# The offset stage of a deformable convolution in supersteps of 32 rows, with one store for each kind of coefficients

## The chip, the cores and the metric

One NeuronCore of a Trainium2 chip runs the whole program: TensorE (PE), VectorE (DVE), ScalarE (ACT), GpSimd (POOL), and SyncE (SP), from whose queue every DMA of this kernel is issued. The metric is the device time of one execution in microseconds (us), the median of several runs.

## The reference, cut to what matters

Four residual layers follow one another on a batch of 8 images of 32 channels and 128 x 128 pixels, each on the normalised result of the one before. The change concerns the second layer, a deformable 3 x 3 convolution:

```python
x = x + _L0_conv_ref(_gn(x), ...)      # depthwise convolution, weights made from the image
x = x + _L1_conv_ref(_gn(x), ...)      # deformable convolution
x = x + _L2_conv_ref(_gn(x), ...)      # wavelet, two convolutions, gelu, inverse wavelet
x = x + _L3_conv_ref(_gn(x), ...)      # convolution of signs, prelu, skip
...
off = conv2d(x, w_off, b_off, pad=1, dil=1)     # 18 offsets at each pixel, 3 x 3 taps
off = jnp.clip(off, -1.0, 1.0)
...
samp = gather(y0, x0) * w00 + gather(y0, x0 + 1) * w01 + gather(y0 + 1, x0) * w10 + gather(y0 + 1, x0 + 1) * w11
out = jnp.einsum('bckhw,ock->bohw', samp, w_def.reshape(w_def.shape[0], C, K * K)) + b_def
```

Since the offsets are clipped to one pixel, the kernel needs no gather: a sample is a sum of the image and its differences in y, in x and in both, shifted by whole pixels, each times the positive or negative part of an offset or a product of two.

## The kernel before

The batch is worked on in two groups of four images (`Fori` over `g`, L487 on SP and its like on the other engines); 4 images x 32 channels fill the 128 partitions. In each group the layers run one after the other. The second layer has two stages.

**The offset stage** makes the offsets of the whole group and writes them to DRAM, in 8 chunks of 16 rows (`QROWS`), each of two steps, so 16 steps. For a chunk `q`:

- ACT normalises 18 rows into one of two tiles `xq` (`normalised_rows`, L874). POOL makes three differences of it (L743 to L748: `E`, `D`, `F`), eight rows at a time, and SP stores the tile and the differences in four DMAs (`store_images`, L502) into `padded_images`.
- PE convolves (`offset_conv`, L1087) into PSUM banks 0 to 3, one bank for each image; the 128 partitions of a bank are four row groups of 4 rows x 32 channels of offsets. ACT copies the banks into `ofb` (`offsets`, L900).
- A step `i` takes two of the images, `u = i % 2`. DVE clips (L1424). ACT makes the positive and negative parts (L889, L890: `halves`) and the first bf16 term (L891); DVE subtracts it (L1429, the rest), ACT makes the second term (L895), DVE the third (L1434, the low). PE swaps the partitions of the offsets (`swap_offsets`, L1098), DVE multiplies the halves by the swapped offsets (L1443) and adds the two products (L1447, the sum); the sums are split into three terms in the same way. Step `i` clips and splits its offsets while it multiplies and splits the products of step `i - 1`.
- SP stores what a step made: the three terms of the offsets (`store_splits` with `s == 0`, L513, into `offset_splits`), those of the products (`s == 1`, L513, into `product_splits`) and the halves (`store_halves`, L520, into `offset_halves`). Each goes out in four DMAs, one for each row group of 32 partitions, since the four row groups of a chunk follow one another in a row of pixels of the DRAM tensor.

The order on SP is written out by hand in `store_chunks` (L523). A tile of halves or terms is used again two steps later, so ACT waits at L886 to L889 for the stores of step `i - 2` (`stk_stored`, `halves_stored`).

**The deform stage** runs over 16 tiles of 8 rows. SP loads the terms (L588), the coefficients out of `offset_halves` (`load_coefficients`, L576, each row to 32 partitions) and the images and differences (L564, L568). PE spreads the terms over the partitions (L1135), DVE and POOL multiply with the shifted images (L1499, L761), and PE sums all products in fp32 (L1161). It begins when all stores of the offset stage have landed (L551 to L557).

## Time and profile before

| | us |
|---|---|
| median of 3 runs | 4532.06 (4531.17 to 4535.05) |
| profiled execution, its own time | 4529.08 |
| its span, first to last instruction | 4526.9 |
| PE busy | 3669.6 (81%) |
| DVE busy | 3272.9 (72%) |
| POOL busy | 2193.7 (48%) |
| ACT busy | 806.6 (18%) |
| share of 16 DMA engines | 59.6% |

Busy times are sums over one execution. The stages have different limits, so a stage is read from its own stretch of the trace. The offset stage of the first group lies at about 330 to 600 us of the span, that of the second at about 2547 to 2818; the deform stages follow them, to about 1666 and 3888. In the names of the trace, `arena` is the one buffer from which all tiles of the stages are cut, and `ps` is PSUM.

### The profile page before, as it was taken

How to read it: one execution, taken by the hardware profiler on the slowest of the kernel's cores; microseconds unless marked ns; L12 is line 12 of the kernel's file. 1: busy time of each engine (PE TensorE's matmuls, PEld its weight loads, DVE VectorE, ACT ScalarE, POOL GpSimd, SP SyncE). 2: the span in 40 equal slices, each digit the busy share in tenths (PEclk: the TensorE clock that was granted, in tenths of full speed). 3: DMA queues.
4: the chain of work that ended last, by engine and by line, in shares of the span. 5: the costliest groups of instructions: out<-in, count | busy, mean ns of one | idle time of the engine just before them, and what ended most of it. 6: DMA issues, size and time to landing. Idle time of an engine off the chain costs nothing.

```text
span 4526.9 us, 77111 instructions
## 1 busy us (share of the span) xinstructions
PE 3669.6 (81%) x23969; PEld 1169.4 (26%) x23997; DVE 3272.9 (72%) x3216; ACT 806.6 (18%) x854; POOL 2193.7 (48%) x1158
## 2 busy tenths in 40 slices
PE   2675469999999977997649643999999999599957
PEld 1232212222222213433213321222222222144422
DVE  3675668888888875777338665888888888577663
ACT  1435410000000012111333443000000000211213
POOL 3135347777778752221002442778777877422100
PEclk9787779999999988998769876999999999799978
DMA  2007789999999962000540376999999999511016
GB/s 97 3 0 243 231 255 321 310 311 318 315 316 314 314 234 72 22 22 0 137 139 0 106 229 206 310 311 319 314 309 316 315 313 313 175 32 27 5 37 165
DMA packets 284532, 879.91 MB, mean 194 GB/s; under 512 B 50776, under 2 KB 83616, under 8 KB 283424
## 3 DMA queue, kind: packets, MB, share of 16 engines
q1 hardware_dynamic: 284448, 878.85, 59.6%
q8 instruction: 46, 0.75, 0.1%
q14 instruction: 38, 0.31, 0.0%
HBM read 696.52 MB, written 153.41 MB: 188 GB/s over the span
## 4 chain that ended last, share of the span: by engine, by line
PE 67%; issue 9%; DVE 7%; SPq 7%; DMA 4%; POOL 3%; ACT 2%; DVEq 1%; ACTq 0%; POOLq 0%
PE ps L1161 27%; PE ps L1135 17%; PE ps L1204 12%; PE ps L1072 3%; PE ps L1245 3%; SPq L513 2%; DVE arena L1405 2%; PE ps L1248 1%; DVE X L1573 1%; PE ps L1171 1%; SPq L502 1%; POOL X L725 1%; DMA arena<-padded_images 1%; SPq L622 1%; SPq L520 1%
## 5 line engine op out<-in xcount | busy, mean ns | idle before, releaser
L1499 DVE SCALAR_TENSOR_TENSOR arena<-ps,arena 128x1024 f32<-128x1024 f32 x1536 | 1791.8, 1218 | 283.3 <-PE ps L1135 229.8
L761 POOL TENSOR_TENSOR arena<-arena 128x1024 f32<-128x1024 f32 x768 | 1664.8, 2187 | 558.0 <-PE ps L1161 340.5
L1161 PE MATMUL ps<-arena,wq 128*32 128x512 f32 (+1 forms) x10752 | 1318.7, 601 | 0.0
L1135 PE MATMUL ps<-arena,sel 108*128 108x512 bf16 (+1 forms) x3072 | 840.7, 384 | 54.2 <-DMA arena<-product_splits 35.2
L1135 PEld LDWEIGHTS ps<-arena,sel 108*128 108x128 bf16 (+1 forms) x3072 | 205.6, 97 | 956.4 <-DVE arena L1499 567.4
L1204 PE MATMUL ps<-arena,conv1T 128*128 128x512 f32 x768 | 351.5, 620 | 120.2 <-POOL arena L448 98.9
L1161 PEld LDWEIGHTS ps<-arena,wq 128*32 128x32 f32 (+1 forms) x10752 | 272.1, 109 | 674.4 <-issue 622.3
L939 ACT ACTIVATE arena<-ps 128x512 f32<-128x512 f32 x128 | 76.5, 598 | 2070.7 <-PE ps L1161 2070.7
L1204 PE MATMUL ps<-arena,conv2T 128*128 x768 | 351.5, 618 | 29.1 <-DVE arena L1540 29.1
L1087 PE MATMUL ps<-arena,woffT 32*32 32x512 f32 x4608 | 191.6, 713 | 169.9 <-ACT arena L874 165.3
L1072 PE MATMUL ps<-arena 128*128 128x512 f32 x640 | 295.9, 622 | 39.0 <-POOL X L725 31.3
L443 POOL TENSOR_TENSOR arena<-arena 128x576 f32<-128x576 f32 x32 | 47.8, 1494 | 506.0 <-DVE arena L443 495.7
L1573 DVE TENSOR_TENSOR X<-ps,X 32x512 f32 x256 | 273.3, 1068 | 10.4 <-PE ps L1227 6.3
L725 POOL TENSOR_TENSOR X<-arena 128x1024 f32 x32 | 85.6, 2675 | 318.0 <-DVE arena L1410 318.0
L1204 PEld LDWEIGHTS ps<-arena,conv1T 128*128 128x128 f32 x768 | 152.4, 200 | 318.5 <-issue 292.2
L1204 PEld LDWEIGHTS ps<-arena,conv2T 128*128 128x128 f32 x768 | 151.7, 199 | 226.4 <-issue 226.4
L1340 DVE BATCH_NORM_STATS2 bnst<-X (+1 forms) x256 | 161.4, 680 | 55.5 <-POOL X L725 31.6
L1245 PE MATMUL ps<-arena,w3S 96*32 96x512 bf16 x2304 | 153.8, 416 | 58.8 <-DMA arena<-arena 49.0
L743 POOL TENSOR_TENSOR arena<-arena 128x1188 f32<-128x1188 f32 x32 | 86.7, 2710 | 234.7 <-ACT arena L874 230.4
L1599 DVE SCALAR_TENSOR_TENSOR arena<-arena,vec 128x1024 f32<-128x1024 f32 x32 | 41.1, 1285 | 205.3 <-ACT arena L996 205.3
L1443 DVE SCALAR_TENSOR_TENSOR arena<-ps,arena 128x1024 f32<-128x1024 f32 x64 | 75.4, 1220 | 145.9 <-PE ps L1098 145.9
L1072 PEld LDWEIGHTS ps<-arena 128*128 128x128 f32 x640 | 125.0, 198 | 208.5 <-issue 165.6
(163 smaller groups left out, 2613.4 us busy)
## 6 DMA issues: line engine op xcount, KB each, us to landing
arena<-offset_halves SPq DMA_DIRECT2D x768, 512.0 KB, 6.9
arena<-padded_images SPq DMA_DIRECT2D x1024, 164.8 KB, 5.0
padded_images<-arena SPq DMA_DIRECT2D x128, 528.0 KB, 4.3
arena<-padded_images SPq DMA_DIRECT2D x128, 494.2 KB, 5.8
arena<-arena SPq DMA_DIRECT2D x192, 146.1 KB, 3.2
offset_splits<-arena SPq DMA_DIRECT2D x128, 192.0 KB, 3.9
arena<-corners SPq DMA_DIRECT2D x128, 148.5 KB, 2.8
corners<-arena SPq DMA_DIRECT2D x64, 264.0 KB, 2.6
```

Of the source, the lines that this page charges most:

```text
L513: sy.dma_start(placed(dst, [[3 * GP * HW, places], [HW, 3 * GP], [1, BANK]]), src)\
L725: po.tensor_tensor(X[:, ds(i * R0 + PADR, R0), :], y[u], r[u], ALU.add).then_inc(x0_done, 1)
L761: po.tensor_tensor(A[x % NA], cf[t % NCF], window(1 + kind, b, tap), ALU.mult)\
L1072: last = nc.tensor.matmul(rows(banks(2 * u + h)), diag[:, t, :], xt[u][:, a:a + 4, 1 + t % 3:1 + t % 3 + W], start=t == 0, stop=t == PE_TA ...
L1087: last = nc.tensor.matmul(rows(banks(b)[C * j:C * j + C]), woffT[lo:lo + C, t, :], xq[x][lo:lo + C, a:a + 4, 1 + t % 3:1 + t % 3 + W], sta ...
L1135: last = nc.tensor.matmul(banks(2 * (n % RING) + h), sel[0:k_rows, tap, b % GP, :], st[kind][e][0:k_rows, PX1 * h:PX1 * h + PX1], start=Tr ...
L1161: last = nc.tensor.matmul(rows(banks(6 + b % 2))[C * q:C * q + C], weights, source, start=of_unit < 2, stop=of_unit >= NITEMS // GB - 2)
L1204: last = nc.tensor.matmul(banks(k).rearrange("p (h t) -> p h t", t=T2), weights[:, y, k, :], source[:, k, ds(y, R2) if conv == 0 else ds(R ...
L1245: nc.tensor.matmul(rows(banks(2 * h + n)[C * b:C * b + C]), w3S[0:3 * C, term, ky, :], sgnk[u][b][0:3 * C, at + ky:at + ky + 4, 0:W], star ...
L1340: nc.vector.bn_stats(bnst[:, ds(c, 1), :].rearrange("p a b -> p (a b)"), X[:, ds(c * 4 + PADR, 4), :].rearrange("p h w -> p (h w)")).then_ ...
L1499: stt(out=A[x % NA], in0=rows(banks(2 * (n % RING), 2)), scalar=0.0, in1=window(1 + kind, b, tap), op0=ALU.max, op1=ALU.mult).then_inc(dve ...
L1573: last = nc.vector.tensor_tensor(dst, banks(4 + 2 * u + par)[C * k:C * k + C, :].rearrange("p (h t) -> p h t", t=T2), dst, ALU.add)
```

## The change

Two chunks form a superstep of 32 rows, four of the tiles of 8 rows that the deform stage works on. A row group of 32 partitions (a column of tiles) now takes rows of one such tile: chunk `q` of a superstep takes the first or the second 4 rows of each of the four tiles. The three DRAM tensors are laid out by tile, so that the 128 partitions of a store have one distance, and each kind goes out in one DMA in place of four. The images are stored as before. A convolution reads from both tiles `xq` of its superstep, so there are three such tiles, all three are normalised ahead of the loop, and the tile of chunk `k + 3` is normalised after the second step of chunk `k` in place of the first. The loops of the stage are written out. The stores of the last rows of `E` and `F` move to the end of the stage, and POOL waits for its own last addition before it clears the edges of the tiles. The loads of the deform stage read the same rows from the new places.

```diff
-    stk_d = nc.dram_tensor("offset_splits", [GB // GP, C, 3, GP, HW], bf16, kind="Internal").ap()
-
-    stz_d = nc.dram_tensor("product_splits", [GB // GP, C // 4, 3, GP, HW], bf16, kind="Internal").ap()
-
-    cf_d = nc.dram_tensor("offset_halves", [GB // GP, C // 2, 2, GP, HW], fp32, kind="Internal").ap()
+    stk_d = nc.dram_tensor("offset_splits", [GB // GP, N0, C, 3, GP, PX0], bf16, kind="Internal").ap()
+
+    stz_d = nc.dram_tensor("product_splits", [GB // GP, N0, C // 4, 3, GP, PX0], bf16, kind="Internal").ap()
+
+    cf_d = nc.dram_tensor("offset_halves", [GB // GP, N0, C // 2, 2, GP, PX0], fp32, kind="Internal").ap()
...
-        xq = [take(QROWS + 2, LW) for _ in range(2)]
+        xq = [take(QROWS + 2, LW) for _ in range(3)]
...
-        STK0 = 16 * 4
-        HLV0 = 16 * 4
+        STK0 = 16
+        HLV0 = 16
...
-                def store_images(i, x, u):
+                def store_images(i):
+                    x, u = i // 2 % 3, i % 2
...
-                def store_splits(s, i, u):
+
+                def store_splits(s, i):
+                    n, h, u = i // 4, i // 2 % 2, i % 2
                     sy.wait_ge(lo_ready[s], 1 + g * N0 + i + 1)
-                    for j in range(4):
-                        px = ds((i - u) * PX0 + BANK * j, BANK)
-                        if s == 0:
-                            src, dst, places = terms[0][u][C * j:C * j + C], stk_d[u, 0:1, 0, 0, px], C
-                        else:
-                            src, dst, places = terms[1][u][C * j + 1:C * j + C:4], stz_d[u, 0:1, 0, 0, px], C // 4
-                        sy.dma_start(placed(dst, [[3 * GP * HW, places], [HW, 3 * GP], [1, BANK]]), src)\
-                          .then_inc(stk_stored[s][u], 16)
-
-                def store_halves(i, u):
+                    src, dst = terms[s][u], (stk_d, stz_d)[s][u, 4 * n, 0:1, 0, 0, BANK * h:BANK * h + BANK]
+                    if s:
+                        src = src[1:P:4]
+                    sy.dma_start(placed(dst, [[3 * GP * PX0, P // 4 if s else P], [PX0, 3 * GP], [1, BANK]]), src)\
+                      .then_inc(stk_stored[s][u], 16)
+
+                def store_halves(i):
+                    n, h, u = i // 4, i // 2 % 2, i % 2
                     hold(sy, halves_multiplied, 2 + g * N0 + i + 1)
-                    for j in range(4):
-                        dst = cf_d[u, 0:1, 0, 0, ds((i - u) * PX0 + BANK * j, BANK)]
-                        sy.dma_start(placed(dst, [[2 * GP * HW, C // 2], [HW, 2 * GP], [1, BANK]]),
-                                     halves[u][C * j:C * j + C:2]).then_inc(halves_stored[u], 16)
-
-                def store_chunks(q, x, ahead, before):
-                    if before:
-                        store_halves(2 * q - 1, 1)
-                    if ahead:
-                        store_images(2 * q + 2, 1 - x, 0)
-                    store_splits(0, 2 * q, 0)
-                    if before:
-                        store_splits(1, 2 * q - 1, 1)
-                    store_halves(2 * q, 0)
-                    if ahead:
-                        store_images(2 * q + 3, 1 - x, 1)
-                    store_splits(0, 2 * q + 1, 1)
-                    store_splits(1, 2 * q, 0)
-
-                store_images(0, 0, 0)
...
+                    dst = cf_d[u, 4 * n, 0:1, 0, 0, BANK * h:BANK * h + BANK]
+                    sy.dma_start(placed(dst, [[2 * GP * PX0, P // 2], [PX0, 2 * GP], [1, BANK]]),
+                                 halves[u][0:P:2]).then_inc(halves_stored[u], 16)
+
+                store_images(0)
+                store_images(1)
+                for i in range(N0 + 1):
+                    if i + 2 < N0:
+                        store_images(i + 2)
+                    if i:
+                        store_halves(i - 1)
+                    if i < N0:
+                        store_splits(0, i)
+                    if i:
+                        store_splits(1, i - 1)
                 for k, tile in ((2, E[1]), (3, F[1])):
                     n = LW if k == 2 else LW - 1
                     sy.dma_start(img_d[k, :, (H + 1) * LW:(H + 1) * LW + n], tile[:, R0 * LW:R0 * LW + n])\
                       .then_inc(last_rows_stored, 16)
-                store_chunks(NQ - 1, 1, False, True)
...
-                    src = cf_d[b // GP, 2 * s, 0:1, b % GP, ds(i * PX0, PX0)]
+                    src = cf_d[b // GP, ds(i, 1), 2 * s, 0, b % GP, 0:PX0]
                     sy.dma_start(cf[n % NCF].rearrange("p h w -> p (h w)"),
-                                 placed(src, [[0, C], [GP * HW, PARTS], [1, PX0]])).then_inc(cf_loaded[n % NCF], 16)
+                                 placed(src, [[0, C], [GP * PX0, PARTS], [1, PX0]])).then_inc(cf_loaded[n % NCF], 16)
...
-                            for s, lo, many, step, src in ((0, 0, 6, 4, stk_d[e, 1:2, 0, 0, ds(i * PX0, PX0)]),
-                                                           (0, VE_ROWS, 12, 2, stk_d[e, 0:1, 0, 0, ds(i * PX0, PX0)]),
-                                                           (1, 0, 6, 1, stz_d[e, 0:1, 0, 0, ds(i * PX0, PX0)])):
+                            for s, lo, many, step, src in ((0, 0, 6, 4, stk_d[e, ds(i, 1), 1, 0, 0, 0:PX0]),
+                                                           (0, VE_ROWS, 12, 2, stk_d[e, ds(i, 1), 0, 0, 0, 0:PX0]),
+                                                           (1, 0, 6, 1, stz_d[e, ds(i, 1), 0, 0, 0, 0:PX0])):
                                 sy.dma_start(st[s][e][lo:lo + 3 * GP * many],
-                                             placed(src, [[step * 3 * GP * HW, many], [HW, 3 * GP], [1, PX0]]))\
+                                             placed(src, [[step * 3 * GP * PX0, many], [PX0, 3 * GP], [1, PX0]]))\
...
-                for x in range(2):
+                hold(po, x0_done, 2 + N0 * (g + 1))
+                for x in range(3):
...
-                with po.Fori(0, NQ // 2) as j:
-                    for x in range(2):
-                        flat = xq[x].rearrange("p h w -> p (h w)")
-                        q = 2 * j + x
...
+                for q in range(NQ):
+                    flat = xq[q % 3].rearrange("p h w -> p (h w)")
+                    po.wait_ge(xt1_ready, g * NQ + q + 1)
+                    for u in range(2):
...
-                def normalised_rows(n, x, first):
-
-                    if not first:
-                        ac.wait_ge(off_conv, g * N0 + 2 * n)
+
+                def normalised_rows(n):
+
+                    if n > 2:
+                        ac.wait_ge(off_conv, 2 + g * N0 + 2 * ((n - 3) // 2 * 2 + 2))
                         for u in range(2):
-                            ac.wait_ge(imgs_stored[u], IMG0 * (g * NQ + n))
-                    ac.activation(xq[x][:, :, 2:W + 2], X[:, ds(n * QROWS + PADR - 1, QROWS + 2), :], ACT.Identity,
-                                  bias=nmr[:, 0:1], scale=rstd[:, 0:1]).then_inc(xt1_ready, 1)
+                            ac.wait_ge(imgs_stored[u], IMG0 * (g * NQ + n - 1))
+                    ac.activation(xq[n % 3][:, :, 2:W + 2], X[:, n * QROWS + PADR - 1:n * QROWS + PADR + QROWS + 1, :],
+                                  ACT.Identity, bias=nmr[:, 0:1], scale=rstd[:, 0:1]).then_inc(xt1_ready, 1)
...
-                for x in range(2):
-                    normalised_rows(x, x, True)
+                for n in range(3):
+                    normalised_rows(n)
...
-                def offset_step(i, k, u, before, ahead=None):
-
+                def offset_step(i):
+
+                    k, u = i // 2, i % 2
...
-                    if ahead is not None:
-                        normalised_rows(*ahead, False)
-
-                offset_step(0, 0, 0, None)
-                offset_step(1, 0, 1, 0)
-                with ac.Fori(0, NQ // 2 - 1) as j:
-                    for x in (1, 0):
-                        n = 2 * j + 2 - x
-                        offset_step(2 * n, n, 0, n - 1, (n + 1, 1 - x))
-                        offset_step(2 * n + 1, n, 1, n)
-                offset_step(N0 - 2, NQ - 1, 0, NQ - 2)
-                offset_step(N0 - 1, NQ - 1, 1, NQ - 1)
+                    if u and k + 3 < NQ:
+                        normalised_rows(k + 3)
+
+                for i in range(N0):
+                    offset_step(i)
...
-                def offset_conv(q, x, taps):
+                def offset_conv(q, taps):
                     if taps[0] == 0:
-                        pe.wait_ge(xt1_ready, g * NQ + q + 1)
+                        pe.wait_ge(xt1_ready, g * NQ + q // 2 * 2 + 2)
                         hold(pe, off_biased, 2 + g * N0 + 2 * q)
                     for t in taps:
                         for j in range(4):
-                            a = t // 3 + 4 * j
+                            x = (q // 2 * 2 + j // 2) % 3
+                            a = R0 * (j % 2) + R1 * (q % 2) + t // 3
...
-                EARLY = range(5)
-                LATE = range(5, TAPS)
-
-                offset_conv(0, 0, range(TAPS))
-                offset_conv(1, 1, EARLY)
-                swap_offsets(0, 0)
-                offset_conv(1, 1, LATE)
-                with pe.Fori(0, NQ // 2 - 1) as j:
-                    for x in (1, 0):
-                        q = 2 * j + 2 - x
+                offset_conv(0, range(TAPS))
+                for q in range(NQ):
+                    if q:
                         swap_offsets(2 * q - 1, 1)
-                        offset_conv(q + 1, 1 - x, EARLY)
-                        swap_offsets(2 * q, 0)
-                        offset_conv(q + 1, 1 - x, LATE)
-                swap_offsets(N0 - 3, 1)
-                swap_offsets(N0 - 2, 0)
+                    if q + 1 < NQ:
+                        offset_conv(q + 1, range(5))
+                    swap_offsets(2 * q, 0)
+                    if q + 1 < NQ:
+                        offset_conv(q + 1, range(5, TAPS))
```

## Rows read from the trace of the kernel before

**Rows 1.** The chain by line, one chunk of the offset stage (442 to 474.4).

```profile
by line: issue 31.9%; SPq L513 22.7%; DMA padded_images<-arena 15.8%; SPq L502 13.3%; SPq L520 8.3%; ACT arena L874 7.1%; POOL arena L748 6.7%; POOL arena L743 0.6%; POOL arena L745 0.4%; SPq L496 0.3%; SPq L506 0.3%; ACTq L874 0.2%; SPq L4
```

**Rows 2.** SP's timeline, one step; start, length, store, count.

```profile
448.81 2.97 SPq L502 DMA_DIRECT2D padded_images<-arena  x4
452.06 4.45 SPq L513 DMA_DIRECT2D offset_splits<-arena  x4
456.81 3.59 SPq L513 DMA_DIRECT2D product_splits<-arena  x4
460.77 2.92 SPq L520 DMA_DIRECT2D offset_halves<-arena  x4
```

**Rows 3.** Windows: stage start, one chunk, deform stage of the first group.

```profile
core 0: us, PE busy (x) PEld busy (x) DVE busy (x) ACT busy (x) POOL busy (x), PEclk, DMA share, GB/s
345.00:376.00 31.00, 15.13 (x298) 6.73 (x300) 23.46 (x20) 21.03 (x21) 15.44 (x7) 0.80 0.82 288
442.00:474.40 32.40, 15.14 (x302) 6.77 (x306) 18.82 (x16) 15.96 (x15) 14.43 (x7) 0.76 0.71 227
605.00:1666.00 1061.00, 1052.48 (x7152) 246.66 (x7152) 928.60 (x828) 37.67 (x63) 832.49 (x384) 0.99 0.93 311
```

**Rows 4.** Waits of ACT in the offset stage: total, times, longest.

```profile
ACT arena L889 <- DMA offset_halves<-arena: 44.5, 8, 7.2
```

**Rows 5.** DVE's timeline, second group, from the clip of step 2.

```profile
2581.74 1.22 DVE L1424 TENSOR_SCALAR ps<-arena 128x1024 f32<-128x1024 f32 x1
2584.73 2.36 DVE L1443 SCALAR_TENSOR_TENSOR arena<-ps,arena 128x1024 f32<-128x1024 f32 x2 [1.78 <-PE ps L1098]
2587.12 1.23 DVE L1447 TENSOR_TENSOR ps<-arena 128x1024 f32<-128x1024 f32 x1
2588.27 2.51 DVE L1429 TENSOR_TENSOR ps<-ps,arena 128x1024 f32<-128x1024 f32 x2
...
2593.01 1.22 DVE L1424 TENSOR_SCALAR ps<-arena 128x1024 f32<-128x1024 f32 x1
...
2613.26 1.22 DVE L1424 TENSOR_SCALAR ps<-arena 128x1024 f32<-128x1024 f32 x1
```

**Rows 6.** DVE's timeline, second group, the end of the stage.

```profile
2787.25 1.22 DVE L1424 TENSOR_SCALAR ps<-arena 128x1024 f32<-128x1024 f32 x1
...
2800.25 2.36 DVE L1434 TENSOR_TENSOR arena<-ps,arena 128x1024 bf16<-128x1024 f32 x2
...
2812.61 1.22 DVE L1434 TENSOR_TENSOR arena<-ps,arena 128x1024 bf16<-128x1024 f32 x1 [1.09 <-ACT arena L895]
```

**Rows 7.** Issues by line: count, ns least, median, most.

```profile
L513 SPq DMA_DIRECT2D offset_splits<-arena x128: 577/982/1602, 358.0 to 2803.9; - x128
...
L520 SPq DMA_DIRECT2D offset_halves<-arena x128: 577/600/1417, 362.7 to 2810.0; - x128
```

**Rows 8.** SP's timeline around the end of the second group's stage.

```profile
2801.93 2.74 SPq L513 DMA_DIRECT2D offset_splits<-arena  x4
...
2813.86 2.88 SPq L513 DMA_DIRECT2D product_splits<-arena  x4
2818.52 1.90 SPq L588 DMA_DIRECT2D arena<-offset_splits  x2
```

**Rows 9.** ACT's timeline, second group, tiles and offset copies.

```profile
2546.70 4.51 ACT L874 ACTIVATE arena<-X,nmr,rstd 128x2304 f32<-128x2304 f32 x2 [1.13 <-DVE X L1328]
...
2580.46 2.11 ACT L900 ACTIVATE arena<-ps,vec 128x1024 f32<-128x1024 f32 x2
...
2591.73 2.30 ACT L874 ACTIVATE arena<-X,nmr,rstd 128x2304 f32 x1
```

**Rows 10.** The sum by line: ns least, median, most.

```profile
L1447 DVE TENSOR_TENSOR ps<-arena x32: 1232/1234/3272, 357.4 to 2808.0; 128x1024 f32<-128x1024 f32 x32
```

**Rows 11.** PE's timeline, the first convolution of the second group.

```profile
2549.26 12.33 PE L1087 MATMUL ps<-arena,woffT 32*32 32x512 f32 x288 [17.78 <-ACT arena L874]
```

**Rows 12.** DMA issues by line: the loads of the coefficients.

```profile
arena<-offset_halves SPq DMA_DIRECT2D x768, 512.0 KB, 6.9
```

## What was predicted before the kernel ran

> **What bounds the kernel now.** I read the page first (busy shares, the 40 slices, the chain), then the chain, the timelines and the waits of the offset stage alone, because the diff touches only that stage and the layout that the deform stage loads from. A step below is what one `offset_step` does: two images of one 16-row chunk, 16 steps per group of four images, two groups.
>
> In a chunk of two steps, the chain runs mainly through SP: its store issues at L513, L502 and L520 hold 44% of it, the small gaps counted as issue 32% more, and the landing of a store 16% [rows 1]. What the reader is to see in SP's timeline is that it never rests: the four kinds of stores of one step take 2.97 + 4.45 + 3.59 + 2.92 = 13.9 us of issue, 16 DMAs, and the next kind starts as soon as the last is out [rows 2]. The windows say that nothing else is full in the same stretch: of 32.4 us PE is busy 15.1, DVE 18.8, ACT 16.0, POOL 14.4, and the 16 DMA engines 0.71 [rows 3]. ACT feels it as a wait at L889: 44.5 us in 8 steps, for the halves of two steps earlier to have landed [rows 4]. So this stage is bound by SP's issue. Over steps 2 to 15 of the second group, the clips at L1424 stand at 2581.74 and 2787.25: 205.5 us for 13 steps, 15.81 each [rows 5, 6]; a single one is 20.25 [rows 5], its neighbour then 11.4.
>
> **The change, part by part.** *Fewer issues.* 4 + 4 + 4 + 4 DMAs of a step become 4 + 1 + 1 + 1; the image stores stay (2.97 us). The new product store has 192 runs of 1 KB, the form of a present split store: 0.58 to 1.60 us, median 0.98. The new split store has 768 runs, the new halves store 256. If an issue costs the same whatever its runs, they take 0.58 each; if it goes with the runs, four times as much as now: 4.45 and 2.4. For the first speaks that 64 runs (halves) and 192 runs (splits) have the same minimum, 577 ns [rows 7], and that without image stores ahead of them four split stores are out in 2.74 us instead of 4.45 [rows 8]: the longer ones wait for room behind the images. SP's step is thus between 4.7 and 2.97 + 2.4 + 4.45 + 1.6 = 11.4 us; I take 6. What then sets the step is not SP.
>
> *What is late next: the chain of DVE, PE and ACT.* The second group shows one step before SP has fallen behind: clip at 2581.74, then 1.78 us idle for the swap on PE, two multiplies 2.36, the sum 1.23, two rests 2.51, then two lows, next clip at 2593.01: 11.27 us. Its successor, behind SP, took 20.25 [rows 5]. In that 11.27 no term is SP's. Two things are added. First, normalising a tile (2.30 us on ACT, [rows 9]) moves from the end of the first step of a chunk, where ACT had slack, to the end of the second, ahead of the two offset copies that the next clip needs. Now the copies start at 2580.46 and the clip 1.28 us later [rows 5, 9]; with the tile ahead of them the clip comes 2.3 later. Behind the clip DVE idles 1.78 us for the swap, which is not delayed, so the multiply slips by 2.3 - 1.78 = 0.5 us; five of the eight chunks have it: 0.2 us per step in the mean (bounds 0 and 5 x 2.3 / 13 = 0.9). Second, the sum at L1447 takes 1.23 us alone and up to 3.27 [rows 10]. It runs long beside POOL's differences, 14.4 us per chunk [rows 3], which will lie closer together: 0.5 us per step (bounds 0 and 2.0). The Trainium skill ("GPSIMD Engine Reference", Specifications) says that POOL and VectorE contend when a VectorE instruction has two SBUF inputs, as this sum has; by it alone, with every sum hit in full, the step would be 13.5 us and the whole 4467. The median of 1.23 says that most are not hit. I take a step of 11.27 + 0.2 + 0.5 = 12.0 us.
>
> *The transfers* move the same bytes. 0.71 of 16.2 us (half of 32.4) is 11.5 us of all 16 engines per step at the present rate of 227 / 0.71 = 320 GB/s; the first steps of the stage reach 288 / 0.82 = 351, which gives 10.5 [rows 3]. That fits under 12.0 but barely. Whether stores of 128 partitions go faster than those of 32 no row shows; I keep 10.5 to 11.5, and more as a rival.
>
> *The end of the stage.* From the clip of step 15 to the last low there are now 2812.61 + 1.22 - 2787.25 = 26.6 us. Free of SP it is one step, 11.3, and the part from the end of the lows of step 14 (2800.25 + 2.36) to the end, 11.2: 22.5, so 4.0 saved [rows 6]. Then the last product store (2.88 us for four) and the first load of the deform stage 4.69 us after the last low [rows 8]: one issue of about 0.7 and the two last-row stores, moved here, take its place. I take 1.0 us gained (0 to 2.2).
>
> *The start.* The first convolution now waits for two normalised tiles instead of one: 4.51 us for two against half of it [rows 9], 2.3 us lost, all on the path, for the offset copies wait for that convolution. POOL's wait for its own last addition is before this and hidden behind the statistics on DVE.
>
> *Nothing else.* Loops written out add instructions on SP, ACT, POOL and PE; the convolution ahead of the loop is written out already and runs its 288 matmul records in 12.33 us without a gap [rows 11], so I give it nothing. PE's 12.3 us of convolution and two swaps per chunk stay under 24. In the deform stage PE is busy 1052 of 1061 us and its DMA share is 0.93 [rows 3]; other row distances in DRAM change nothing as long as the loads stay under PE.
>
> **The sum.** Per group 13 x (15.81 - 12.0) = 49.5, plus 4.0, minus 2.3, plus 1.0: 52.2 us; two groups 104. The profiled execution took 4529.08 us (span 4526.9 and 2.2 around it), so 4425; the median of the runs stands 3.0 above it: 4428 us. Each us of the step is 26 us of the total. With a step of 11.3 it is 4410, with 12.7 it is 4446.
>
> **The rivals.**
>
> *The transfers become the bound.* At 11.5 us of 12.0 they are close, and every store of a step lies in one queue: halves issued behind 2 MB of images land late, and L889 waits again. Against it: images are issued two steps ahead, so the queue has work while DVE computes. Step 13 to 14.5: 4454 to 4493 us.
>
> *No gain.* The step stays 16 us because landing, not issuing, sets it: 16% of the chain is a landing [rows 1]. The Trainium skill ("DMA: Bandwidth & Descriptors", Issuing engines are not separate DMA queues) speaks for it: the time to initiate a DMA is usually small beside the DMA. The trace disagrees: 13.9 us of issue beside 11.5 us of transfer. It would need transfers 1.4 times as long as now: 4532 us. That one store is still cut into four issues would come to the same.
>
> *Slower.* The deform stage loads its coefficients from rows that lie 8 KB apart instead of 128 KB. They are 768 x 512 KB = 393 MB [rows 12] of 2 x 1061 us x 311 GB/s = 660 MB, 0.55 of the 0.93 DMA share when taken at equal rates. If these loads get more than 0.07 / 0.55 = 13% slower, PE waits for them; from 22% on (share 1.05, 5% of 2122 us) they eat the 104 us. At 30%: share 1.095, 200 us lost, 4630. No row shows a load slowed by the distance between its rows, so this is unlikely.
>
> *More gain.* Step 11.3 with faster transfers and a start that is hidden: below 4405.
>
> **How the numbers follow.** Forecast (step 11.3 to 12.7) 0.70, transfers 0.15, no gain 0.04, slower deform 0.05, more gain 0.06. The time is that of the likeliest, 4428. The range leaves out the slow deform stage, no gain and the outer parts of the two beside the forecast: 4400 to 4475. 0.2% is 9 us, about what a measurement of this kernel can tell from no change; beyond it faster 0.91, within it 0.04, slower 0.05.
>
> **What would show it.** In the profile after: L513's and L520's successors issue 7 DMAs per step with SP idle between them; the clips at equal distances of about 12 us, 13 of them in 150 to 160; L889's wait for the halves gone, or nearly; the DMA share of the stage 0.85 to 0.95; the deform stage of the first group unchanged at 1061 us. Clips at 13 us or more with SP or L889 waiting for landings would show the transfers as the bound; a deform stage over 1075 us would show the loads slower. The prediction would be wrong above all if the 768-run store holds SP for longer than 5 us, or if the swap, delayed behind a convolution, adds to each step.

## The result and the profile after

The changed kernel takes 4416.6 us (median of 4 runs, 4405.46 to 4424.12) against 4532.04 before (4 runs, 4531.17 to 4535.05): a ratio of 0.9742, 95% interval 0.9716 to 0.9768, so 115 us less. The forecast was 4428, in a range of 4400 to 4475. The profiled execution took 4423.59 us with a span of 4421.8, 105.1 below the span before.

The gain is in the offset stages. The clips of steps 2 to 15 now lie 148.1 and 148.2 us apart in the two groups, where they lay 206.6 and 205.5 apart; that is 11.40 us per step. First the chain by line over two steps, 440 to 463:

```profile
by line: issue 26.8%; DVE ps L1404 21.0%; DVE arena L1409 20.2%; PE ps L1080 17.5%; DVE arena L1418 16.0%; DVE ps L1422 0.6%; DVEq L1416 0.2%; DVEq L1421 0.2%
```

SP's stores, which held 44% of it [rows 1], are gone from the chain. It now runs through DVE's rest (L1404), low (L1409) and multiply (L1418), and PE's swap (L1080). SP's timeline over the same stretch shows why (start, length, store, count):

```profile
449.19 0.54 SPq L513 DMA_DIRECT2D product_splits<-arena  x1
449.84 4.20 SPq L503 DMA_DIRECT2D padded_images<-arena  x4
454.15 1.50 SPq L520 DMA_DIRECT2D offset_halves<-arena  x1
459.63 0.54 SPq L513 DMA_DIRECT2D offset_splits<-arena  x1
460.82 0.54 SPq L513 DMA_DIRECT2D product_splits<-arena  x1
```

In a step where all four kinds show, SP issues for 4.20 + 1.50 + 0.54 + 0.54 = 6.8 us; for the rest of the step it mostly waits for DVE to make the next terms. Before, the four kinds of the step shown took 13.9 us, one right behind the other [rows 2]. ACT's wait for landed halves, 44.5 us in eight steps [rows 4], is gone from 395 to 520 us. The issues by line (least, median and most, in ns) answer to [rows 7]:

```profile
L513 SPq DMA_DIRECT2D offset_splits<-arena x32: 533/540/1352, 357.9 to 2688.8; - x32
L513 SPq DMA_DIRECT2D product_splits<-arena x32: 535/536/1457, 368.0 to 2701.2; - x32
...
L520 SPq DMA_DIRECT2D offset_halves<-arena x32: 534/886/1612, 365.4 to 2695.4; - x32
```

A run is one contiguous piece of a store. 768, 192 and 256 runs all have the same minimum, 0.53 us: in these three stores the issue does not go with the runs. Next the windows that answer to [rows 3]: stage start, two steps, deform stage of the first group.

```profile
core 0: us, PE busy (x) PEld busy (x) DVE busy (x) ACT busy (x) POOL busy (x), PEclk, DMA share, GB/s
345.00:376.00 31.00, 22.68 (x469) 10.25 (x466) 20.85 (x16) 19.90 (x19) 26.39 (x12) 0.83 0.87 332
440.00:463.00 23.00, 14.46 (x299) 5.96 (x300) 20.28 (x17) 15.94 (x16) 13.33 (x7) 0.87 0.85 320
548.70:1605.30 1056.60, 1048.03 (x7119) 245.53 (x7120) 925.82 (x826) 37.67 (x63) 833.03 (x384) 0.99 0.97 312
```

DVE is the fullest engine of the stage, 20.3 of 23.0 us. The 16 DMA engines are at 0.85 of 11.5 us, so a step moves its bytes in 9.8 us; before it was 11.5. The deform stage of the first group is as long as before (1056.5 by the same measure, first to last spread matmul). What DVE does between the clips, from its timeline (in brackets the idle time and its releaser):

```profile
439.74 1.23 DVE L1399 TENSOR_SCALAR ps<-arena 128x1024 f32<-128x1024 f32 x1 [2.07 <-ACT arena L887]
440.88 2.35 DVE L1418 SCALAR_TENSOR_TENSOR arena<-ps,arena 128x1024 f32<-128x1024 f32 x2
443.25 1.27 DVE L1422 TENSOR_TENSOR ps<-arena 128x1024 f32<-128x1024 f32 x1
...
449.08 1.22 DVE L1399 TENSOR_SCALAR ps<-arena 128x1024 f32<-128x1024 f32 x1
450.87 2.36 DVE L1418 SCALAR_TENSOR_TENSOR arena<-ps,arena 128x1024 f32<-128x1024 f32 x2 [0.58 <-PE ps L1080]
453.26 2.89 DVE L1422 TENSOR_TENSOR ps<-arena 128x1024 f32<-128x1024 f32 x1
456.07 2.41 DVE L1404 TENSOR_TENSOR ps<-ps,arena 128x1024 f32<-128x1024 f32 x2
458.38 2.41 DVE L1409 TENSOR_TENSOR arena<-ps,arena 128x1024 bf16<-128x1024 f32 x2
462.87 1.23 DVE L1399 TENSOR_SCALAR ps<-arena 128x1024 f32<-128x1024 f32 x1 [2.08 <-ACT arena L887]
```

The steps alternate: 9.34 us, in which DVE hardly rests, then 13.79, which holds three things: a swap waited for (0.58), a sum of 2.89 us instead of 1.23, and 2.08 us of waiting for the offset copies (L887), which queue on ACT behind the normalising of a tile. 2 x 9.3 of DVE's own work, plus 0.58, 1.7 and 2.08, is 23.0 of the pair's 23.13.

### The profile page after: what moved, and what is told of

It reads as the page before. It is cut to its first block, busy times and chain, and to the rows that moved or that the text cites. A ratio compares the mean times of both kernels' runs of the same rounds, so it can differ in the third digit from the quotient of the medians.

```text
span 4421.8 us, 75881 instructions
## 1 busy us (share of the span) xinstructions
PE 3671.7 (83%) x23969; PEld 1165.8 (26%) x23997; DVE 3276.5 (74%) x3216; ACT 808.0 (18%) x854; POOL 2194.2 (50%) x1162
## 4 chain that ended last, share of the span: by engine, by line
PE 67%; DVE 11%; issue 9%; DMA 4%; POOL 3%; SPq 3%; ACT 1%; DVEq 1%; ACTq 0%; POOLq 0%
PE ps L1136 27%; PE ps L1110 16%; PE ps L1179 12%; PE ps L1053 4%; PE ps L1220 3%; DVE arena L1380 2%; DMA arena<-padded_images 2%; DVE ps L1404 2%; DVE arena L1409 2%; PE ps L1223 1%; DVE X L1548 1%; PE ps L1080 1%; PE ps L1146 1%; DVE arena L1418 1%; SPq L555 1%
## 5 line engine op out<-in xcount | busy, mean ns | idle before, releaser
L1474 DVE SCALAR_TENSOR_TENSOR arena<-ps,arena 128x1024 f32<-128x1024 f32 x1536 | 1790.4, 1217 | 286.6 <-PE ps L1110 222.3
L1110 PEld LDWEIGHTS ps<-arena,sel 108*128 108x128 bf16 (+1 forms) x3072 | 205.5, 97 | 958.6 <-DVE arena L1474 570.0
L1574 DVE SCALAR_TENSOR_TENSOR arena<-arena,vec 128x1024 f32<-128x1024 f32 x32 | 41.1, 1285 | 206.6 <-ACT arena L977 206.6
L1080 PE MATMUL ps<-arena,swap 128*128 128x512 bf16 x164 | 64.0, 544 | 137.2 <-DVE arena L1409 136.5
L1514 DVE TENSOR_TENSOR arena<-arena,ps 128x512 f32<-128x512 f32 x64 | 43.7, 683 | 132.1 <-PE ps L1179 126.0
```

What stands on the lines that cost most here:

```text
L1080: last = nc.tensor.matmul(banks(6 + h), swap[:, :], split[0][t][u][:, BANK * h:BANK * h + BANK], start=t == 0, stop=t == 2)
L1110: last = nc.tensor.matmul(banks(2 * (n % RING) + h), sel[0:k_rows, tap, b % GP, :], st[kind][e][0:k_rows, PX1 * h:PX1 * h + PX1], start=Tr ...
L1474: stt(out=A[x % NA], in0=rows(banks(2 * (n % RING), 2)), scalar=0.0, in1=window(1 + kind, b, tap), op0=ALU.max, op1=ALU.mult).then_inc(dve ...
```

## The experiments

`after again` is the changed kernel in a second set of runs, so that the versions timed beside it on one chip have their own yardstick. 

> The changed kernel once more, unchanged, beside the next ones: its first four times lay between 4405 and 4424 us. All theories expect the same spread; it is the yardstick for differences of 10 to 30 us.

It took 4417.02 us against 4530.46, ratio 0.9751 (0.9737 to 0.9764), clips 147.9 us apart in both groups. The result repeats.

**Issues back to four each, the rest of the change kept.**

```diff
-                    sy.dma_start(placed(dst, [[2 * GP * PX0, P // 2], [PX0, 2 * GP], [1, BANK]]),
-                                 halves[u][0:P:2]).then_inc(halves_stored[u], 16)
+                    for j in range(4):
+                        dst = cf_d[u, 4 * n + j, 0:1, 0, 0, BANK * h:BANK * h + BANK]
+                        sy.dma_start(placed(dst, [[2 * GP * PX0, C // 2], [PX0, 2 * GP], [1, BANK]]),
+                                     halves[u][C * j:C * j + C:2]).then_inc(halves_stored[u], 16)
...
```

The two kinds of terms go out in four issues in the same way. 

> The changed kernel with all three merged stores cut back into four issues each, one for each row group; the superstep, the new layout, the third tile, the order on SP and the written-out loops stay. If the number of issues is what the change saved, SP has 13 to 14 us of issue per step again: a step of 14.5 to 16 us in place of 11.4, 80 to 120 us more than the changed kernel, 4495 to 4535 us. If the order of the stores, the third tile, the layout or the loops made the gain, it stays at 4405 to 4425 us. If part of it came from those, it lies between, and the step tells how much.

Measured: 4469.26 us (4466.62 to 4472.78) against 4530.48, ratio 0.9864 (0.9847 to 0.988); 13.06 us per step. SP's timeline, and the wait of ACT from 395 to 540 that answers to [rows 4] (total, times, longest):

```profile
446.10 3.84 SPq L521 DMA_DIRECT2D offset_halves<-arena  x4
449.98 2.86 SPq L513 DMA_DIRECT2D offset_splits<-arena  x4
452.89 2.90 SPq L513 DMA_DIRECT2D product_splits<-arena  x4
455.90 3.89 SPq L503 DMA_DIRECT2D padded_images<-arena  x4
459.91 3.75 SPq L521 DMA_DIRECT2D offset_halves<-arena  x4
```

```profile
ACT arena L877 <- DMA offset_halves<-arena: 54.4, 11, 7.9
```

SP is the bound again, without a rest. This kernel gains 61 us on the one before where the changed kernel gains 115, so the merge, on top of the other changes, is worth some 54 us. The other 61 came with four issues each: the case in between, for which the expectation gave no time. The round of SP shown is 13.8 us, where a step of before took 15.8: with the addresses written out there is under 0.15 us between two kinds where there was about 0.3, and the split stores take 2.86 where they took 4.45 [rows 2].

There is a third difference, which [rows 2] do not show. Before, SP did rest, once in a chunk: its halves were out, and the images had to wait for POOL's differences, which had waited for ACT to normalise the next tile. POOL's and SP's lines just ahead of [rows 2], in the kernel before:

```profile
441.89 2.70 POOL L743 TENSOR_TENSOR arena<-arena 128x1188 f32<-128x1188 f32 x1 [19.04 <-ACT arena L874]
443.76 2.97 SPq L520 DMA_DIRECT2D offset_halves<-arena  x4
446.45 2.17 POOL L748 TENSOR_TENSOR arena<-arena 128x1187 f32<-128x1187 f32 x1
```

SP's next issue starts at 448.81 [rows 2], 2.1 us after its halves; in the next two chunks this rest is 2.6 and 2.2 us. Over six steps (before 416 to 513, here 403 to 483) a step fell from 16.2 to 13.2 us: per step, rests of 0.9 us and more went from 1.4 us to 0, the short gaps from 0.9 to 0.3 and the issues themselves from 13.8 to 12.9. By this steps 2 to 15 of the two groups are 73 us shorter together, and the rest of the kernel is some 12 longer. Which edit gave how much of them, the third tile, the order, the layout or the written-out addresses, was not tested.

**The merge alone, in the layout of before.** The kernel before, each kind in one store with a destination of four dimensions, the four rows of `BANK` pixels outermost:

```diff
-                    for j in range(4):
-                        px = ds((i - u) * PX0 + BANK * j, BANK)
...
+                    px = ds((i - u) * PX0, BANK)
...
+                    sy.dma_start(placed(dst, [[BANK, 4], [3 * GP * HW, places], [HW, 3 * GP], [1, BANK]]), src)\
```

> The kernel before with nothing but the merge: each kind goes out in one issue, with the row group as a fourth, outermost dimension of the destination (a distance of 512 pixels), in the old layout; two tiles, old order, old loops. If the number of issues is all that counts and one store runs as wide as four did, the stage falls to a step of 11.4 to 12.5 us: 4405 to 4440 us. If a store whose outermost distance has only four places runs on fewer of the 16 engines, its transfers take up to four times as long and the stage is bound by them: a step over 16 us and a time above 4532 us. The layout by tile would then be what makes the merge pay.

Measured: 4770.73 us (4764.23 to 4773.81), ratio 1.0525 (1.0508 to 1.0543); 23.3 us per step, half as long again as before. SP's timeline and the window of some two steps:

```profile
445.71 1.47 SPq L510 DMA_DIRECT2D offset_splits<-arena  x1
447.47 9.92 SPq L510 DMA_DIRECT2D product_splits<-arena  x1
457.75 1.96 SPq L516 DMA_DIRECT2D offset_halves<-arena  x1
460.09 8.42 SPq L502 DMA_DIRECT2D padded_images<-arena  x4
```

```profile
440.00:486.00 46.00, 16.50 (x335) 7.31 (x331) 20.07 (x16) 15.85 (x15) 13.35 (x7) 0.67 0.45 159
```

The stage moves 159 GB/s at a DMA share of 0.45, and one issue holds SP for 9.92 us behind the stores ahead of it. The Trainium skill ("DMA: Bandwidth & Descriptors", Rules for kernel authors) says that a DMA whose outermost dimension has fewer than 16 places uses no more engines than that; with 4 outermost these stores would run on 4 of 16. The share and the time agree, though the profile does not show which engine took what. So the layout by tile, not the number of issues by itself, makes the merge pay.

**Only the halves in four.** The first diff, for `offset_halves` alone. 

> The changed kernel with only the store of the halves cut back into four issues (10 DMAs per step). If the step is now set by the chain of DVE, with SP idle for some 4 us of it, the 1.9 us of issue more are hidden: the step stays at 11.4 us and the time within 10 us of the changed kernel, 4405 to 4435 us. If every issue still counts, each of the 32 steps is 1.9 us longer: 60 us more, about 4475 us.

Measured: 4600.72 us (4596.04 to 4610.33), ratio 1.0156 (1.0139 to 1.0173): 184 us more than the changed kernel, which neither case of the expectation had. The offset stage did not change (clips 147.8 and 146.7 us apart, three more issues hidden in SP's rest). The deform stages did: 1147.5 and 1149.4 us. SP's timeline between two tiles of that stage, and the packets that carried instructions (packets, MB, share), here and then in the changed kernel:

```profile
815.79 6.16 SPq L564 DMA_DIRECT2D arena<-offset_halves  x5
830.68 1.97 SPq L576 DMA_DIRECT2D arena<-offset_splits  x2
...
q14 instruction: 193, 1.58, 0.1%
```

```profile
q14 instruction: 44, 0.35, 0.0%
```

Between 821.95 and 830.68 SP issues nothing, where the changed kernel has 0.3 us between two tiles (at 836.5), and there are 149 more instruction packets. This reads as SP's loop over the tiles being loaded again while it runs, though the profile does not name the engine whose instructions the packets carry.

**Padding on SP.** Whether it was the halves or only the place of the loop, 48 semaphore increments on SP ahead of the stage's stores tell:

```diff
+                for _ in range(48):
+                    sy.sem_inc(phases_begun, 1)
```

> The changed kernel with 48 increments of a semaphore that nobody waits for, on SP, ahead of the stores of the offset stage, where SP has nothing to do; they move the code behind them by as much as the 48 additional issues of the kernel with halves in four did. If it is the place of SP's deform loop in its code that makes it load that loop anew for every tile, the deform stages take 1148 us each again, the queue of instructions shows some 200 packets in place of 50, and the time is about 4595 us. If the four stores of the halves themselves were the cause, the time stays at 4405 to 4427 us.

One run took 4607.12 us beside 4535.7, the offset stage unchanged (148.2 and 147.0), the deform stages 1150.8 and 1155.6, and 193 instruction packets again. No store differs from the changed kernel, so the place of the deform loop in SP's code is enough to cost this. Yet with all three kinds in four, which is still more code, the stages were not slowed; which places are bad was not tried.

**More bytes.** The image tile is stored a second time, 528 KB more per step.

```diff
+                        if k == 0:
+                            sy.dma_start(again_d[:, ds((i * R0 + row) * LW, R0 * LW)], src).then_inc(imgs_stored[u], 16)
```

> The changed kernel with one more store per step: the normalised tile goes a second time to another DRAM tensor (528 KB, a fifth image store), which nothing reads. The DMA share of the stage was 0.85 of 11.5 us; this adds about 1.4 us of all engines. If the chain of DVE sets the step, the transfers take the slack: share 0.95 or more, step 11.4 to 11.9, at most 15 us more, 4405 to 4440 us. If the transfers set it, each of the 32 steps grows by 1.4 us: 45 us more, about 4460 us.

Measured: 4431.04 us (4429.31 to 4433.52), ratio 0.9779 (0.9763 to 0.9796); 12.2 us per step. Two steps of it:

```profile
440.00:464.40 24.40, 16.89 (x332) 6.96 (x303) 20.43 (x17) 16.06 (x15) 13.59 (x7) 0.79 0.92 348
```

At the 320 / 0.85 = 376 GB/s of the changed kernel the extra bytes are 1.4 us of transfer per step; the step grew by 0.8, part of it in two steps of some 15 us at the start of each group. In the profiled execution steps 2 to 15 took 21 us more in the two groups together, of the 37 that 26 times 1.4 would be; by the medians the kernel lost 14 us. So neither case of the expectation came out clean: the transfers do not set every step, but more than half of the added ones was felt.

**The sum and POOL's differences.** The two sums of the timeline above differ, 1.27 and 2.89 us. POOL's timeline of the changed kernel has a difference that runs across the start of the second:

```profile
452.90 2.16 POOL L734 TENSOR_TENSOR arena<-arena 128x1187 f32<-128x1187 f32 x1
```

First try: POOL waits with its differences for a sum.

```diff
+                        if 2 * q + u > 4:
+                            po.wait_ge(prods_ready, g * N0 + 2 * q + u - 5 + 2)
```

> The changed kernel with one wait more on POOL: the three differences of a tile start only when the sum of the step has been made, so that they no longer run beside it. In the changed kernel the 16 sums of a group took 10.8 us more than 16 times 1.23 us, up to 3.0 us each. If that lies on the path, all sums fall to 1.23 us and the two groups gain 15 to 22 us: 4390 to 4405 us. If it is hidden behind ACT, the time stays at 4405 to 4425 us. If the differences then come too late for SP, the steps grow and it is slower.

Measured: 4412.36 us (4407.82 to 4419.14), ratio 0.9737 (0.9724 to 0.975), steps as before and sums still up to 3.2 us: the wait was for a sum one step too early, so the run decides nothing. Then with the wait one sum later:

```diff
+                        if 2 * q + u > 3:
+                            po.wait_ge(prods_ready, g * N0 + 2 * q + u - 4 + 2)
```

> The changed kernel with POOL's differences of a tile held back until the sum of one step later than in the first try, which left them beside the next sum. If the sums then fall to 1.23 us and lie on the path, 15 to 22 us less than the changed kernel: 4395 to 4402 us. If the sums fall and the time does not, they were hidden behind the delay of the clip. If the images then come too late for SP, the steps grow.

Measured: 4399.78 us (4397.97 to 4406.69) against 4535.7, ratio 0.9706 (0.9692 to 0.9719), where the changed kernel had 0.9742 and 0.9751. Per step 10.71 us. The sum by line, in the changed kernel and here, answering to [rows 10]:

```profile
L1422 DVE TENSOR_TENSOR ps<-arena x32: 1232/1422/2999, 360.0 to 2695.3; 128x1024 f32<-128x1024 f32 x32
```

```profile
L1424 DVE TENSOR_TENSOR ps<-arena x32: 1232/1234/2819, 360.1 to 2678.3; 128x1024 f32<-128x1024 f32 x32
```

All sums but the first of each group take 1.23 us now. They were on the path: 0.7 us per step, 9 us per group. The Trainium skill ("SBUF — State Buffer", SBUF: two separate sides) says that a VectorE operation with two SBUF inputs and a GpSimd operation that reads SBUF exclude each other, the later one blocked until the first is done. The trace agrees within 0.15 us: 453.26 to the end of POOL's difference at 455.06 is 1.8 us, plus 1.23 is 3.0, and the sum took 2.89. This is the fastest version found.

**The tile between the two offset copies.** ACT normalises ahead of the second copy in the first step of a chunk, no longer ahead of both in the second.

```diff
                         offsets(i, 0)
+                        if 0 < k and k + 2 < NQ:
+                            normalised_rows(k + 2)
                         offsets(i + 1, 1)
...
-                    if u and k + 3 < NQ:
-                        normalised_rows(k + 3)
```

> The changed kernel with the normalising of a tile moved between the two offset copies of the next step, so that the clip needs one copy alone ahead of it. In the changed kernel DVE idles 2.07 us before each of five clips of a group. If the wait for the swap behind the clip covers the delay, as the prediction had it, the idle time moves to the multiply and the gain is about 0.3 us at each of ten places, 3 us: 4402 to 4425 us. If the delay counts in full, it is 10 x 2.07 = 21 us: 4385 to 4403 us.

Measured: 4417.81 us (4409.59 to 4421.35), ratio 0.9746 (0.9733 to 0.9759): no change. In the first group clip 1 to clip 2 fell back to 9.9 us and the next step rose to 14.5 (11.6 and 12.4 in the second); the later steps alternate less (10.0 to 13.1), but DVE now waits for the swap instead:

```profile
DVE arena L1417 <- PE ps L1079: 15.5, 11, 1.8
```

against 7.5 us in 7 waits in the changed kernel, over the same stretch (395 to 520). A clip that comes late hides its own swap. The same with the first wait on POOL:

> The two edits together, POOL behind the sum and the tile between the copies. If the sums are on the path and the tile is covered, 18 to 25 us less than the changed kernel: 4385 to 4405 us. If both count in full, 40 us less, 4370 to 4385 us. If neither does, 4405 to 4425 us.

It took 4410.68 us (4406.02 to 4412.62), ratio 0.9734 (0.9721 to 0.9747), no more than the early wait alone. The later wait and the tile together were not run.

**Keeping PE at work ahead of the swap.** PE's timeline of the changed kernel has the same six matmuls of a swap in two lengths:

```profile
449.52 1.24 PE L1080 MATMUL ps<-arena,swap 128*128 128x512 bf16 x5 [1.17 <-DVE arena L1409]
...
461.32 2.34 PE L1080 MATMUL ps<-arena,swap 128*128 128x512 bf16 x5 [6.13 <-DVE arena L1409]
```

The first comes after 1.17 us of rest, at a granted clock of 1.00 (2.4 GHz, window 449 to 452); the second after 6.13 us of rest, at 0.50 (1.2 GHz, 461.32 to 463.2). The length of the rest alone does not settle it: the swap at 472.64 took 1.24 us after 2.61 us of rest, the one at 495.75 took 2.20 after 2.56. So here is the tile between again, with eight matmuls on zeros ahead of the last tap:

```diff
+                        if taps[0] and t == TAPS - 1:
+                            for n in range(8):
+                                nc.tensor.matmul(banks(n % 4)[:, 0:3 * P], zeros[:, 0:P], zeros[:, 0:3 * P],
+                                                 start=False, stop=False)
```

> The changed kernel with the tile between the two copies, and with eight matmuls of zeros (384 columns) ahead of the last tap of each second part of a convolution, which add nothing to its result and keep PE at work. In the changed kernel the swap takes 1.24 us where PE worked up to 2.6 us before and 2.34 us where it had idled 4 us and more. If the swap at the lower clock is on the path of a step once the tile has moved, some 12 of the 32 swaps get 1.1 to 1.3 us shorter: 12 to 16 us less than with the tile alone, 4400 to 4406 us. If it is hidden, 4410 to 4420 us. If the filling delays the convolution, the offset copies come later and it is slower.

Measured: 4432.74 us (4423.44 to 4434.45), ratio 0.9768 (0.9754 to 0.9782): some 10 us slower than without, though the intervals overlap a little. PE's timeline, then ACT's wait:

```profile
431.10 5.43 PE L1065 MATMUL ps<-zeros 128*128 128x384 f32 x16
436.45 1.15 PE L1072 MATMUL ps<-arena,woffT 32*32 32x512 f32 x32
437.76 1.24 PE L1083 MATMUL ps<-arena,swap 128*128 128x512 bf16 x5 [0.16 <-issue]
```

```profile
ACT arena L887 <- PE ps L1072: 15.8, 5, 4.3
```

The swaps are short as intended, but the filler (16 records, 5.43 us) holds the convolution back, and the offset copies wait for that. What a short swap alone is worth stays open.

## Why the prediction was right, and where its sizes were off

The sum was made against the profiled execution: 104 us forecast, 105.1 in the spans; the medians differ by 115, since the profiled execution of after lies 7 us above its median and that of before 3 below. Group by group, the first group gives 58.5 (steps) + 4.1 (end) + 0.5 (load start) - 2.4 (start) - 3.8 (first steps) = 56.9 where 52.2 was forecast, the second, whose deform stage was 2.7 us longer in this execution, 55; the layers around took some 7 us longer. So the agreement of the totals is in part luck: the steps gave 17 us more than forecast, and the first steps, the second deform stage and the layers around took 16 back.

*SP is the bound.* Right: with fewer issues it rests, with four each it is the bound again. But the prediction gave the whole fall of the step to fewer issues, and these are less than half of it: with four issues each, the other changes alone brought the step from 15.8 to 13.06 us, and the merge from there to 11.40. The prediction had read that SP never rests and starts the next kind as soon as the last is out; it did rest once in a chunk, behind POOL and the tile that POOL waited for, and the third tile was priced as a cost alone. The forecast of the step did not hang on this, since DVE's chain sets it once SP is off the path, whichever change frees SP.

The price taken for a merged store, between 0.58 and 4.45 us, came out at the low end: 0.54 at the median for the splits and the products, 0.89 for the halves, which come out behind the images. SP's step, taken as 6 us, is 6.8 in the one shown, where the images take 4.20 instead of 2.97.

*The step of 12.0.* Right in what it is made of (DVE's chain with swap, tile and sum), 0.6 too long. The term that was mis-sized is the 11.27 it was built on: it has 1.78 us of waiting for the swap in every step, and in the step whose clip waited behind a tile there is none, in its neighbour 0.58, since the swap there ran at the higher clock. With the sums freed, tile included, the step is 10.71. The clips were to stand at equal distances of about 12 us; they stand 9.3 and 13.8 apart in turn, and the equal distance holds only for the mean. The tile was argued rightly as covered by that wait, and moving it gained nothing. The sum, taken as 0.5 us per step, was worth 0.7. The case of every sum hit in full, 13.5 us, stayed away: 19 of the 32 sums took more than 1.3 us, eleven of them 2.6 to 3.0.

*The transfers.* Taken as 10.5 to 11.5 us per step, they are 9.8. The rival in which they become the bound stayed away by some 1.6 us per step in the mean, but that room was not free: 1.4 us more of transfer lengthened the step by 0.8.

*End and start.* The end was forecast as 22.5 us and is 22.55, the start as 2.3 and is 2.4 in the first group (1.2 in the second). DVE's timeline at the end, to be set beside [rows 6]:

```profile
2678.63 1.22 DVE L1399 TENSOR_SCALAR ps<-arena 128x1024 f32<-128x1024 f32 x1
...
2699.95 1.23 DVE L1409 TENSOR_TENSOR arena<-ps,arena 128x1024 bf16<-128x1024 f32 x1 [1.09 <-ACT arena L882]
```

The load start gained 0.5, not 1.0: from the last low to the first load it is now 4.17 us and was 4.69 [rows 6, 8].

```profile
2701.21 0.54 SPq L513 DMA_DIRECT2D product_splits<-arena  x1
2701.79 1.09 SPq L536 DMA_DIRECT2D padded_images<-arena  x2
2705.35 2.02 SPq L575 DMA_DIRECT2D arena<-offset_splits  x2
```

*The first two steps* were taken as unchanged, and that step failed: clip 1 to clip 2 went from 9.95 and 11.0 us in the two groups to 13.7 and 13.8. A tile is now normalised there too, ahead of the offset copies, and POOL's differences come early:

```profile
360.00 2.62 DVE L1422 TENSOR_TENSOR ps<-arena 128x1024 f32<-128x1024 f32 x1
...
369.34 1.23 DVE L1399 TENSOR_SCALAR ps<-arena 128x1024 f32<-128x1024 f32 x1 [2.08 <-ACT arena L887]
```

1.4 us of sum and 2.08 of waiting: both had been priced for later steps, and neither for this one.

*Loops written out, nothing given.* The outcome fits (1056.6 us of deform stage), the reason does not. The prediction looked at PE's code only; had SP's deform loop fallen elsewhere in its code, the change would have been a loss, as the two versions above 4600 us show. They came to the time of the slower rival by another way than the one priced.

*The loads from nearer rows* were taken as unchanged. They are somewhat slower: the DMA share of the first group's deform stage went from 0.93 [rows 3] to 0.97 at the same rate, and the loads of the coefficients land after 7.4 us at the median instead of 6.9 [rows 12] (7.0 in `after again`). By the prediction's own working 0.04 of 0.55 is 7%, under the 13% at which PE would wait, so it cost nothing here. That the distance between the rows is the cause is not shown, since the loads of the images land later too (5.7 us instead of 5.0), and their rows did not move.

## What to carry to other kernels

Where a queue's issues are back to back and nothing else is full, count its issues and the rests between them, not its bytes; merge the issues in a layout whose outermost dimension stays long, since a merge with four places outermost lost 240 us here. Then price the next chain with its waits step by step, because a late step hides the wait of its neighbour, and include the first steps. After any edit of a queue, look at all later stages for gaps and at the instruction packets before judging the edit.

## What the runs showed of the hardware

A loop on SP can slow down through where it lies in the code: the same deform loop took 1057 and 1063 us or 1147 to 1156, with 44 or 193 packets of instructions, after an edit of another stage or mere padding. An issue on SP cost 0.54 us at the median for 192 as for 768 runs. A sum with both inputs in SBUF took up to 3.0 us beside POOL's differences (3.3 before [rows 10]) and 1.23 without them. A swap took 1.24 us at 2.4 GHz, after 1.17 us of rest on PE, and 2.34 at 1.2 GHz, after 6.13.
